# Moving steps in a hand-ordered cross-attention and ternary feed-forward kernel: value weights, weight sums, ternary tiles, H4, the second projection and the last products

## The chip, the cores and the metric

The kernel runs on one core of one Trainium2 chip. The metric is device time in microseconds (us) of one launch; lower is better. Engines are named as on the page of the profile: PE is TensorE's matmul stream and PEld its weight loads, DVE is VectorE, ACT is ScalarE, POOL is GpSimd, and SP is SyncE, which only issues DMAs here. L with a number is a line of the kernel before.

## The reference

Four sequences of 512 tokens (width 256) attend to a context of 1601 rows each, then pass a feed-forward layer whose weights are made ternary:

```python
def _ternary(w):
    scale = jnp.maximum(jnp.mean(jnp.abs(w)), 1e-08)
    return jnp.clip(jnp.round(w / scale), -1.0, 1.0)   # its value; the rest is for gradients
def xattn(Q, K, V, ..., mask):
    q = Q @ Wq + bq;  k = K @ Wk + bk;  v = V @ Wv + bv
    scores = where(mask == 0, -1e9, einsum('bqd,bkd->bqk', q, k) * 0.25)
    return einsum('bqk,bkd->bqd', softmax(scores), v) @ Wo + bo
def ffn(x, W1, b1, W2, b2):
    h = gelu(einsum('bsd,fd->bsf', x, _ternary(W1)) + b1)     # exact gelu, 1024 wide
    return einsum('bsf,df->bsd', h, _ternary(W2)) + b2
x = x + tanh(g_xattn[0]) * xattn(_layernorm(x), ctx, ctx, ..., mask)
x = x + tanh(g_ffn[0]) * ffn(_layernorm(x), W1, b1, W2, b2)
```

## The kernel before

The work is a chain of named steps for each of four sequences ("batches" in the code), written out by hand in tables. Every engine walks the same tables in the same order, each doing its share of a step, and semaphores join them. Most steps are an exchange: PE writes one of four PSUM banks (`e_ps`, used in rotation, L443-447), ACT copies the bank to SBUF as a high part (`high`, L710), and DVE writes the rest as a low part and frees the bank (`low`, L885). A step on PE therefore waits until the step four uses earlier has been freed by DVE. Products of split numbers are three matmuls (high by high, low by high, high by low).

The names: WqT, WkT, WvT transpose attention weights; M is the product of the query and key weights, Wvo that of the value and output weights (it waits until all earlier banks are free, L549), and bvo its bias row. X, C and T transpose the normalised tokens, the context, and the probabilities (T0 to T15: four per row tile of 128 tokens). Q is the tokens by M. S1 and S2 spread the mean of |W1| and of |W2| to all partitions, which gives the ternary threshold; A0 to A3 and B0 to B3 transpose W1 and W2 and turn them into ternary tiles on DVE (`take`, L900, two DVE instructions each). Scores (`scores`, L459; 16 per sequence, written N0 to N7 where the first eight of the next sequence are computed early) go to two other banks (`s_ps`); DVE adds the mask and takes the row maximum (`mask_scores`, L946), ACT takes the exponential in two shares per row tile (`exps`, L729). `attend` (L610) multiplies probabilities by context, one half of the tokens (h is 0 or 1) at a time, in 13 key steps k into `acc`; `KEY[h][k]` lists the steps that follow key step k. O0 and O1 project each half by Wvo, DVE adds it to the tokens (`attended`) and does the second layernorm, Y0 and Y1 transpose that, H0 to H7 are the first ternary product with Gelu on ACT (`hidden`, L771), and F0 to F7 the second ternary product into `acc` (`second_product`, L646). F3 and F7 end a half; DVE adds the result and SP stores 2 tiles (`store_ready`, L1097).

A sequence runs: scores 8 to 15 with T0 to T7 between them; half 0 with `KEY[0]`; half 1 with `KEY[1]`; the `TAIL` (L87). The last sequence has its own lists. Ahead of the first sequence stands a prologue (`PRO`, L73, with the first eight scores in `PRO_SCORES`). In it ACT runs the first two exponentials and the sum of |W1| when it comes to score 4 (L857-860), ahead of its part of WvT. `FIRST_KEY` (L94) places the ternary steps, which run in the first sequence only. POOL turns the second half of the mask into an additive bias (`mbias`, two tiles, L420, counted by `mask_far`); DVE's score 12 and ACT's T2 wait for both tiles, since T2 writes where the raw mask lies.

Of the kernel before, what the change touches and what calls it, by code (L numbers as in the profile page):

```python
# [75 lines left out]
PRO_SCORES = {"C3": [0], "C5": [1], "C7": [2, 3, 4], "WvT": [5], "Wvo": [6], "S1": [7]}  # L76

WARM = 9

# [2 lines left out]
KEY = [{0: ["T8"], 1: ["T11", "T10"], 2: ["T9"], 3: ["T12"], 5: ["T13", "T15"], 8: ["T14", "C0"],  # L82
        10: ["X0", "X1"], 11: ["C1"], 12: ["Q0"]},
       {1: ["C2"], 2: ["Q1", "C3", "O0"], 4: ["N0", "C4", "C5"], 5: ["N1"], 7: ["C6", "C7"], 9:
        ["N2"], 11: ["Y0"]}]
# [3 lines left out]
LAST_TAIL = ["H0", "O1", "H1", "H2", "H3", "F0", "F1", "F2", "Y1", "F3", "H4", "H5", "H6", "H7",  # L89
             "F4", "F5", "F6", "F7"]  # L90
LAST_KEY = {2: ["O0"], 9: ["Y0"]}
GELU_AT = 5

FIRST_KEY = [{2: ["A0"], 3: ["A1"], 4: ["A2"], 6: ["A3"]},  # L94
             {0: ["S2"], 3: ["B0"], 5: ["O0"], 6: ["B1"], 8: ["B2"], 10: ["B3"]}]

EXP_AT = {2: (13, 14), 3: (1, 4), 0: ("N3", "O1")}
ROUND_AT = (8, 9, 10, 11)  # L100


# [6 lines left out]

W2_SUM_AT = 11


def uses(first, last):

    def keep(names):
        return [u for u in names if not (last and u[0] in "XQCN") and not (first and u == "O0")]
    plan = {"score": dict(SCORE)}
    plan["key"] = [{k: keep(KEY[h].get(k, [])) + (FIRST_KEY[h].get(k, []) if first else [])  # L120
                    for k in range(KT)} for h in range(2)]
    if last:
        plan["key"][1] = {k: LAST_KEY.get(k, []) for k in range(KT)}
    plan["tail"] = LAST_TAIL if last else TAIL
# [58 lines left out]
def build(nc, x, ctx_in, mask, g_x, g_f, Wq, bq, Wk, bk, Wv, bv, Wo, bo, W1, b1, W2, b2, out):  # L183
    with ExitStack() as stack:
# [81 lines left out]
        w1abs = alias("w1abs", [P, FT, D], F32, pt_lo_at)  # L266
# [56 lines left out]
        def _(sp):  # L323
# [117 lines left out]
        def _(pe):  # L441
# [196 lines left out]
            def step(at, name):  # L638
                if name[0] == "N":
                    scores(at.b + 1, int(name[1:]))  # L640
                elif name[0] == "F":
                    second_product(at, int(name[1:]))
                else:
                    one(at, name)

            def second_product(at, i):  # L646

                h, g = divmod(i, 4)
                pe.wait_ge(e_free, at.use(f"H{i}") + 1)
                for f in (2 * g, 2 * g + 1):  # L650
                    for t in (2 * h, 2 * h + 1):
                        q = slice(t * P, (t + 1) * P)
                        for j, part in enumerate((pt_hi, pt_lo)):

                            ins = nc.tensor.matmul(acc[h][:, (t % 2) * D:(t % 2 + 1) * D],  # L655
                                                   part[:, f, q], w2T[:, f, :],
                                                   start=f == 0 and t % 2 == 0 and j == 0,
                                                   stop=f == FT - 1 and t % 2 == 1 and j == 1,
                                                   skip_group_check=True)
                if g == 3:  # L660
                    ins.then_inc(y_full, 1)
# [47 lines left out]
        def _(act):  # L709
# [77 lines left out]

            def batch(b):
                at = Batch(b)
                exps(b, 1, 0)  # L790
                exps(b, 1, 1)
                if at.first:
                    act.wait_ge(mask_ready, 2)
                for n in range(AHEAD, NS):
                    if at.first and n == AHEAD + 2:
                        act.wait_ge(mask_far, 2)
                    for name in at.plan["score"][n]:
                        one(at, name)
                    for share in range(2):
                        if n == EXP_AT[2][share]:  # L800
                            exps(b, 2, share)
                    if n in ROUND_AT and not at.first:
                        context_high(b, ROUND_AT.index(n))
                for h in range(2):
                    for k in range(KT):
# [6 lines left out]
                        if at.first and h == 0 and k == W2_SUM_AT:  # L812
# [11 lines left out]
            def step(at, name):  # L824
                if name[0] == "H":
                    hidden(at, int(name[1:]))
                elif name[0] not in "NF":
                    one(at, name)

            load_x(act, xl, 0, xl_loaded)  # L830
# [2 lines left out]
            for i, name in enumerate(PRO):  # L833
# [38 lines left out]
        def _(dve):  # L872
# [27 lines left out]
            def take(count, name, bank):  # L900
# [20 lines left out]
                elif kind in "AB":  # L921

                    if name == "A0":
                        dve.wait_ge(e_free, PRO.index("S1") + 1)
# [172 lines left out]
            def store_ready(at, h):  # L1097

                dve.wait_ge(x1b_ready, 2 * at.b + (h + 1))
                dve.wait_ge(y_full, 2 * at.b + (h + 1))  # L1100
                for t in (2 * h, 2 * h + 1):
                    nc.vector.scalar_tensor_tensor(
                        out=xr[:, t, :], in0=acc[h][:, (t % 2) * D:(t % 2 + 1) * D],
                        scalar=tg[:, 1:2], in1=xr[:, t, :], op0=ALU.mult,
                        op1=ALU.add).then_inc(y_taken, 1)

            def step_of(at, name):
# [97 lines left out]
```

## Time and profile before

| what | value |
|---|---|
| median of 3 runs | 318.16 us (316.93 to 318.39) |
| the profiled execution's own time | 314.07 us |
| its span, first to last instruction | 312.3 us |
| PE busy | 292.6 us (94%) |
| DVE busy | 216.2 us (69%) |
| ACT busy | 168.0 us (54%) |
| POOL busy | 66.2 us (21%) |
| granted TensorE clock | 1.000 |

The profile is that of one execution, whose own time lies 1.3% under the median of the three runs; 1.8 us of it lie outside the span. Busy times are summed per engine; a PE matmul's row ends later than the next one starts, since matmuls are pipelined, so stretches of PE are read from start to start.

### The profile page before, as it was taken

How to read it: one execution, taken by the hardware profiler on the slowest of the kernel's cores; microseconds unless marked ns; L12 is line 12 of the kernel's file. 1: busy time of each engine (PE TensorE's matmuls, PEld its weight loads, DVE VectorE, ACT ScalarE, POOL GpSimd, SP SyncE). 2: the span in 40 equal slices, each digit the busy share in tenths (PEclk: the TensorE clock that was granted, in tenths of full speed). 3: DMA queues.
4: the chain of work that ended last, by engine and by line, in shares of the span. 5: the costliest groups of instructions: out<-in, count | busy, mean ns of one | idle time of the engine just before them, and what ended most of it. 6: DMA issues, size and time to landing. Idle time of an engine off the chain costs nothing.

```text
span 312.3 us, 5730 instructions
## 1 busy us (share of the span) xinstructions
PE 292.6 (94%) x2142; PEld 281.2 (90%) x2142; DVE 216.2 (69%) x726; ACT 168.0 (54%) x329; POOL 66.2 (21%) x60
## 2 busy tenths in 40 slices
PE   7986889989979999999999999999999999999995
PEld 6775879889969999999999999999999999999884
DVE  3786379997797648967668659967768558525753
ACT  2547457363119398644129398643147597631742
POOL 1005992000010108500010109300011019101010
PEclk9999999999999999999999999999999999999999
DMA  7997006030000005600000114600000112000000
GB/s 209 365 298 261 4 3 210 10 127 0 2 0 2 15 21 169 209 3 0 2 3 1 34 38 133 212 1 2 0 2 0 36 36 68 1 2 0 2 34 34
DMA packets 18355, 19.91 MB, mean 64 GB/s; under 512 B 2708, under 2 KB 17560, under 8 KB 18328
## 3 DMA queue, kind: packets, MB, share of 16 engines
q1 hardware_dynamic: 17256, 19.02, 18.7%
q10 hardware_dynamic: 1072, 0.53, 0.7%
q8 instruction: 17, 0.28, 0.4%
q14 instruction: 10, 0.08, 0.1%
HBM read 17.45 MB, written 2.10 MB: 63 GB/s over the span
## 4 chain that ended last, share of the span: by engine, by line
PE 70%; DVE 13%; ACT 12%; issue 3%; DMA 1%; DVEq 0%
PE acc L629 20%; PE s_ps L455 18%; PE e_ps L455 13%; PE e_ps L450 12%; PE acc L655 5%; ACT e_ps L779 4%; ACT pt_hi L784 3%; ACT probs L734 2%; DMA xl<-in_x_dram 1%; DVE junk L931 1%; DVE pt_lo L1093 1%; DVE pt_lo L1082 1%; DVE xT_lo L897 1%; DVE xl L1008 1%; DVE w2T L934 1%
## 5 line engine op out<-in xcount | busy, mean ns | idle before, releaser
L629 PE MATMUL acc<-pt_hi,c_hi 128*128 128x256 f32 (+1 forms) x208 | 62.8, 302 | 0.0
L629 PE MATMUL acc<-pt_hi,c_lo 128*128 128x256 f32 (+1 forms) x208 | 58.7, 282 | 0.0
L629 PE MATMUL acc<-pt_lo,c_hi 128*128 128x256 f32 (+1 forms) x208 | 58.6, 282 | 0.0
L455 PE MATMUL s_ps<-cT_hi,qT_hi 128*128 128x400 f32 (+1 forms) x128 | 47.6, 372 | 2.7 <-DVE cmax L954 1.3
L897 DVE TENSOR_TENSOR pt_lo<-e_ps,pt_hi 128x512 fp32r<-128x512 f32 (+1 forms) x64 | 36.9, 586 | 16.6 <-ACT pt_hi L720 15.7
L720 ACT ACTIVATE pt_hi<-e_ps 128x512 fp32r<-128x512 f32 (+1 forms) x64 | 31.4, 510 | 30.0 <-PE e_ps L450 29.9
L432 POOL TENSOR_TENSOR xr<-xr,tb 128x256 f32<-128x256 f32 x16 | 11.5, 738 | 163.3 <-DVE xn L1008 163.3
L455 PE MATMUL s_ps<-cT_hi,qT_lo 128*128 128x400 f32 (+1 forms) x128 | 44.2, 345 | 0.0
L455 PE MATMUL s_ps<-cT_lo,qT_hi 128*128 128x400 f32 (+1 forms) x128 | 44.2, 345 | 0.0
L954 DVE CUSTOM_DVE_ANT_0 probs<-s_ps,mbias 128x402 f32<-128x402 f32 (+1 forms) x64 | 36.5, 570 | 6.7 <-issue 6.5
L410 POOL TENSOR_TENSOR c_lo<-raw,c_hi 128x1024 fp32r<-128x1024 f32 (+1 forms) x16 | 31.5, 2005 | 43.9 <-ACT c_hi L742 43.9
L629 PEld LDWEIGHTS acc<-pt_lo,c_hi 128*128 128x128 f32 (+1 forms) x208 | 39.7, 191 | 0.1
L629 PEld LDWEIGHTS acc<-pt_hi,c_hi 128*128 128x128 f32 (+1 forms) x208 | 39.6, 190 | 0.1
L629 PEld LDWEIGHTS acc<-pt_hi,c_lo 128*128 128x128 f32 (+1 forms) x208 | 39.4, 190 | 0.0
L734 ACT ACTIVATE probs<-probs,nmax 128x1024 f32<-128x1024 f32 (+1 forms) x32 | 30.7, 959 | 9.3 <-DVE nmax L967 9.2
L1093 DVE TENSOR_TENSOR pt_lo<-e_ps,pt_hi 128x512 fp32r<-128x512 f32 x32 | 22.1, 691 | 19.3 <-ACT pt_hi L784 19.1
L655 PE MATMUL acc<-w2T,pt_hi 128*128 128x256 f32 x128 | 32.9, 292 | 1.2 <-DVE pt_lo L1093 0.2
L779 ACT ACTIVATE e_ps<-e_ps,b1c 128x256 f32<-128x256 f32 x64 | 25.9, 447 | 14.3 <-PE e_ps L455 14.3
L450 PE MATMUL e_ps<-ident,probs 128*128 128x128 f32 (+1 forms) x208 | 31.9, 272 | 0.0
L455 PE MATMUL e_ps<-xT_hi,w1T 128*128 128x256 f32 x128 | 31.3, 283 | 0.4 <-DVE xT_lo L897 0.4
L655 PE MATMUL acc<-w2T,pt_lo 128*128 128x256 f32 x128 | 31.6, 281 | 0.0
L455 PE MATMUL e_ps<-xT_lo,w1T 128*128 128x256 f32 x128 | 31.3, 283 | 0.0
(125 smaller groups left out, 609.5 us busy)
## 6 DMA issues: line engine op xcount, KB each, us to landing
raw<-in_ctx_dram SPq DMA_DIRECT2D x4, 1536.0 KB
mask_i<-in_mask_SxS_ik_dram SPq DMA_DIRECT2D x4, 800.5 KB, 10.0
xr<-in_x_dram SPq DMA_DIRECT2D x4, 512.0 KB, 4.1
out_dram<-xr SPq DMA_DIRECT2D x8, 256.0 KB, 2.1
xl<-in_x_dram SPq DMA_DIRECT2D x3, 512.0 KB, 4.0
w1raw<-in_L_ffn_W_dram SPq DMA_DIRECT2D x1, 1024.0 KB, 9.4
w2raw<-in_L_ffn_W_dram SPq DMA_DIRECT2D x1, 1024.0 KB, 4.7
xl<-in_x_dram ACTq DMA_DIRECT2D x1, 512.0 KB, 4.5
```

The lines of the kernel that those rows point to most:

```text
L410: nc.gpsimd.tensor_tensor(c_lo[0:n, k, :], raw[0:n, k, :], f32(c_hi[0:n, k, :]), ALU.subtract).then_inc(c_split, 1)
L432: ins = nc.gpsimd.tensor_tensor(xr[:, t, :], xr[:, t, :], tb2[:], ALU.add)
L450: return nc.tensor.transpose(out_, in_, ident[0:n, 0:n])
L455: ins = nc.tensor.matmul(ps, l, r, start=start and i == 0, stop=stop and i == len(parts) - 1)
L629: ins = nc.tensor.matmul(acc[h][:, d * D:(d + 1) * D], l, r, start=k == 0 and d == 0 and i == 0, stop=k == KT - 1 and d == DC - 1 and i == ...
L655: ins = nc.tensor.matmul(acc[h][:, (t % 2) * D:(t % 2 + 1) * D], part[:, f, q], w2T[:, f, :], start=f == 0 and t % 2 == 0 and j == 0, stop ...
L720: nc.scalar.activation(pick(dst), psum_view(bank, rows, width, parts), ACT.Identity, bias=bias, scale=scale).then_inc(e_hi, 1)
L734: nc.scalar.activation(v, v, ACT.Exp, bias=nmax[:, t:t + 1], accum_out=sums[:, t, h:h + 1]).then_inc(exp_done, 1)
L779: ins = nc.scalar.activation(ps[:, j * D:(j + 1) * D], ps[:, j * D:(j + 1) * D], ACT.Gelu, bias=b1c[:, f:f + 1])
L897: ins = nc.vector.tensor_tensor(pick(dlo), ps, hi, ALU.subtract)
L954: nc.vector.tensor_tensor_reduce(probs[:, t % 2, k], s_ps[c % SB][:, 0:w], mbias[:, t, k], 1.0, MASKED, ALU.add, ALU.max, cmax[:, t % 2, c ...
L1093: nc.vector.tensor_tensor(pt_lo[dst], e_ps[at.bank(name)][:].rearrange("p (f q) -> p f q", f=2), f32(pt_hi[dst]), ALU.subtract).then_inc(e ...
```

## The change

The same instructions are issued, but for their order and for the last sequence's end:

- The first two exponentials go behind ACT's part of WvT, the next two into scores 8 and 9 of the first sequence, and the sum of |W1| into its score 10 (it now writes bf16 scratch into the space of `xn2`). S1 leaves the prologue for half 0, key step 1, and A0 to A3 stand at key steps 2, 4, 6, 9 instead of 2, 3, 4, 6.
- The sum of |W2| goes from half 0, key step 11 to half 1, key step 2; S2 from half 1, key step 0 to 4; B0 and B1 from key steps 3 and 6 to 7 and 10; B2 and B3 from key steps 8 and 10 into the tail of the first sequence, behind N4 and N5.
- In sequences 0 to 2, Y0 leaves half 1 (key step 11) for the tail, between N3 and O1, and H4 stands in front of F3.
- In the last sequence F6 and F7 are replaced by E2 and E3, which finish token tile 2 and then tile 3; tile 3 accumulates in the other `acc` bank, and each tile has a store of its own.

```diff
-       "C6", "C7", "WvT", "Wvo", "S1", "bvo"]
+       "C6", "C7", "WvT", "Wvo", "bvo"]
...
-TAIL = ["N3", "O1", "H0", "N4", "H1", "H2", "N5", "H3", "F0", "N6", "F1", "Y1", "F2", "N7", "F3",
-        "H4", "H5", "H6", "H7", "F4", "F5", "F6", "F7"]
+TAIL = ["N3", "Y0", "O1", "H0", "N4", "H1", "H2", "N5", "H3", "F0", "N6", "F1", "Y1", "F2", "N7",
+        "H4", "F3", "H5", "H6", "H7", "F4", "F5", "F6", "F7"]
...
-                for h in range(2):
-
-                    sp.wait_ge(y_taken, b * TT + 2 * h + 2)
-                    sp.dma_start(of(ov, b, "b p t d -> (b p) t d")[:, 2 * h:2 * h + 2, :],
-                                 xr[:, 2 * h:2 * h + 2, :]).then_inc(out_stored, 16)
+                for first, end in ((0, 2), (2, 3), (3, 4)) if at.last else ((0, 2), (2, 4)):
+
+                    sp.wait_ge(y_taken, b * TT + end)
+                    sp.dma_start(of(ov, b, "b p t d -> (b p) t d")[:, first:end, :],
+                                 xr[:, first:end, :]).then_inc(out_stored, 16)
...
+                apart = at.last and h == 1
+                if apart and g == 0:
+                    pe.wait_ge(y_taken, at.b * TT + 2)
...
+            def end_product(at, t):
+
+                q = slice(t * P, (t + 1) * P)
+                for i in (6, 7):
+                    pe.wait_ge(e_free, at.use(f"H{i}") + 1)
+                    for f in (2 * (i % 4), 2 * (i % 4) + 1):
+                        for j, part in enumerate((pt_hi, pt_lo)):
+                            ins = nc.tensor.matmul(y_out(at, t), part[:, f, q], w2T[:, f, :],
+                                                   start=False, stop=f == FT - 1 and j == 1,
+                                                   skip_group_check=True)
+                ins.then_inc(y_full, 1)
...
-                exps(b, 1, 0)
-                exps(b, 1, 1)
+                if not at.first:
+                    exps(b, 1, 0)
+                    exps(b, 1, 1)
...
+                        if at.first and n == FIRST_EXP_AT[share]:
+                            exps(b, 1, share)
...
+                    if at.first and n == W1_SUM_AT:
+                        sum_of_w1()
...
-                    if n == NCH:
+                    if n == NCH + 1:
                         exps(0, 0, 0)
                         exps(0, 0, 1)
-                        sum_of_w1()
```

Three places show what this does to an engine's row of instructions. L numbers in rows of the changed kernel are its own lines. The first is ACT from the end of the prologue into the first scores: `wT` is its part of WvT, `rep` its part of the bias, `tg`, `vo_hi` and `tb` follow Wvo and bvo, `pt_hi` are T0 and later. Before:

```order
L734 ACTIVATE probs,sums<-probs,nmax 128x1024
L734 ACTIVATE probs,sums<-probs,nmax 128x577
L761 ACTIVATE w1abs,wsum<-w1raw 128x2048
L838 ACTIVATE wT<-e_ps 128x512
L754 ACTIVATE rep<-ones,bvc 128x128 x2
L862 ACTIVATE tg<-graw 128x2
L720 ACTIVATE vo_hi<-e_ps 128x512
L864 ACTIVATE tb_75<-tb_75,tg 128x256
L866 ACTIVATE tb_74<-tb_74,tg 128x256
L734 ACTIVATE probs,sums<-probs,nmax 128x1024
L734 ACTIVATE probs,sums<-probs,nmax 128x577
L720 ACTIVATE pt_hi<-e_ps 128x4x128 x3
```

The same place of the changed kernel:

```order
L871 ACTIVATE wT<-e_ps 128x512
L782 ACTIVATE rep<-ones,bvc 128x128 x2
L761 ACTIVATE probs,sums<-probs,nmax 128x1024
L761 ACTIVATE probs,sums<-probs,nmax 128x577
L894 ACTIVATE tg<-graw 128x2
L747 ACTIVATE vo_hi<-e_ps 128x512
L896 ACTIVATE tb_75<-tb_75,tg 128x256
L898 ACTIVATE tb_74<-tb_74,tg 128x256
L747 ACTIVATE pt_hi<-e_ps 128x4x128
L761 ACTIVATE probs,sums<-probs,nmax 128x1024
L747 ACTIVATE pt_hi<-e_ps 128x4x128
L761 ACTIVATE probs,sums<-probs,nmax 128x577
```

The exponentials and the sum no longer stand ahead of `wT`; the second pair stands between the first `pt_hi`, and `w1abs` comes behind the third of them, just past this piece.

The second place is DVE at the end of half 1 of the first sequence: `junk` and `w2T` make one ternary tile, `xT_lo` is Y0's low part, `pt_lo<-acc` the low part of the attention result that O1 needs, and `probs,cmax` is the masking of N3. Before:

```order
L931 TENSOR_SCALAR junk<-e_ps,thr 128x512
L934 SCALAR_TENSOR_TENSOR w2T<-e_ps,thr,junk 128x512
L897 TENSOR_TENSOR xT_lo<-e_ps,xT_hi 128x2x256
L1082 TENSOR_TENSOR pt_lo<-acc,pt_hi 128x2x256
L883 MEMSET gate 128x1
L954 ISA probs,cmax<-s_ps,mbias 128x399
L954 ISA cmax 128x1
L960 TENSOR_REDUCE smax<-cmax 128x1
L967 TENSOR_SCALAR nmax<-smax,r 128x1
L1042 SCALAR_TENSOR_TENSOR xr<-e_ps,gain,xr 128x256 x2
```

The same place of the changed kernel:

```order
L963 TENSOR_SCALAR junk<-e_ps,thr 128x512
L966 SCALAR_TENSOR_TENSOR w2T<-e_ps,thr,junk 128x512
L1114 TENSOR_TENSOR pt_lo<-acc,pt_hi 128x2x256
L915 MEMSET gate 128x1
L986 ISA probs,cmax<-s_ps,mbias 128x399
L986 ISA cmax 128x1
L992 TENSOR_REDUCE smax<-cmax 128x1
L999 TENSOR_SCALAR nmax<-smax,r 128x1
L929 TENSOR_TENSOR xT_lo<-e_ps,xT_hi 128x2x256
L1074 SCALAR_TENSOR_TENSOR xr<-e_ps,gain,xr 128x256 x2
```

The tile above `pt_lo` is B1 now where it was B3, and `xT_lo` has moved behind `nmax`. The third place is DVE in the tail of the first sequence: the two `pt_lo` rows are the low parts of H0 and H1, the masking between them is N4, and what follows H1 is the last part of the second layernorm (`xn`). Before:

```order
L1093 TENSOR_TENSOR pt_lo<-e_ps,pt_hi 128x2x256
L883 MEMSET gate 128x1
L954 ISA probs,cmax<-s_ps,mbias 128x402
L954 ISA cmax 128x1
L1093 TENSOR_TENSOR pt_lo<-e_ps,pt_hi 128x2x256
L995 TENSOR_TENSOR rt<-rs 128x4
L996 TENSOR_TENSOR rt<-rt,scaled 128x4
L1001 SCALAR_TENSOR_TENSOR rt<-rt 128x4
L1003 SCALAR_TENSOR_TENSOR rs<-rt,rs 128x4
L1008 TENSOR_SCALAR xn_65<-xr,mv,rs 128x256 x2
```

The same place of the changed kernel:

```order
L1125 TENSOR_TENSOR pt_lo<-e_ps,pt_hi 128x2x256
L915 MEMSET gate 128x1
L986 ISA probs,cmax<-s_ps,mbias 128x402
L986 ISA cmax 128x1
L963 TENSOR_SCALAR junk<-e_ps,thr 128x512
L966 SCALAR_TENSOR_TENSOR w2T<-e_ps,thr,junk 128x512
L1125 TENSOR_TENSOR pt_lo<-e_ps,pt_hi 128x2x256
L1027 TENSOR_TENSOR rt<-rs 128x4
L1028 TENSOR_TENSOR rt<-rt,scaled 128x4
L1033 SCALAR_TENSOR_TENSOR rt<-rt 128x4
L1035 SCALAR_TENSOR_TENSOR rs<-rt,rs 128x4
L1040 TENSOR_SCALAR xn_65<-xr,mv,rs 128x256 x2
```

A ternary tile (B2) now stands between N4's masking and H1's low part; B3 stands likewise between N5's masking and H3's low part.

## Rows read from the trace of the kernel before

**Rows 1.** Windows by stage: busy us and instructions of PE, PEld, DVE, ACT, POOL.

```profile
50.63:69.69 19.06, 17.65 (x143) 16.80 (x143) 17.55 (x51) 9.30 (x17) 0.00 (x0) 1.00 0.25 86
69.69:92.93 23.24, 21.03 (x161) 20.37 (x160) 19.19 (x58) 6.02 (x13) 1.42 (x2) 1.00 0.00 1
92.93:115.30 22.37, 22.12 (x169) 21.70 (x170) 14.24 (x48) 16.33 (x32) 1.44 (x2) 1.00 0.04 13
```

**Rows 2.** Waits of PE: who waited for whom, us in total, times, longest.

```profile
PE e_ps L554 <- ACT wT L838: 4.5, 2, 3.7
PE e_ps L455 <- DVE pt_lo L1082: 3.6, 4, 2.2
```

**Rows 3.** The chain that ended last, prologue: start us, us, what.

```profile
27.84 2.00 ACT probs L734 x4
29.84 1.89 ACT w1abs L761 x2
32.35 1.98 PE e_ps L554 x8
```

**Rows 4.** Timeline, end of prologue: PE's score 5 and ACT's part of WvT.

```profile
27.29 0.45 PE L455 MATMUL s_ps<-cT_hi,qT_hi 128*128 128x400 f32 x1
...
31.64 0.58 ACT L838 ACTIVATE wT<-e_ps 128x512 f32<-128x512 f32 x1
```

**Rows 5.** Timeline of POOL: the two far tiles of the mask's bias.

```profile
26.89 11.22 POOL L420 TENSOR_SCALAR mbias<-mask_i 128x1601 bf16<-128x1601 int32 x2 [25.40 <-DVE r L1019]
```

**Rows 6.** Timeline of DVE: score stage and half 0, first sequence.

```profile
41.14 0.69 DVE L897 TENSOR_TENSOR pt_lo<-e_ps,pt_hi 128x512 fp32r<-128x512 f32 x1 [2.95 <-ACT pt_hi L720]
41.76 0.57 DVE L954 CUSTOM_DVE_ANT_0 probs<-s_ps,mbias 128x402 f32<-128x402 f32 x1
...
43.36 0.69 DVE L897 TENSOR_TENSOR pt_lo<-e_ps,pt_hi 128x512 fp32r<-128x512 f32 x1
...
63.65 0.74 DVE L931 TENSOR_SCALAR junk<-e_ps,thr 128x512 bf16<-128x512 f32 x1
64.42 0.75 DVE L934 SCALAR_TENSOR_TENSOR w1T<-e_ps,thr,junk 128x512 fp32r<-128x512 f32 x1
66.79 1.29 DVE L897 TENSOR_TENSOR xT_lo<-e_ps,xT_hi 128x512 fp32r<-128x512 f32 x2 [0.42 <-ACT xT_hi L720]
```

**Rows 7.** Timeline, first sequence, half 1's end: attention's low part, then O1.

```profile
92.10 0.68 DVE L1082 TENSOR_TENSOR pt_lo<-acc,pt_hi 128x512 fp32r<-128x512 f32 x1
92.93 0.36 PE L455 MATMUL e_ps<-vo_hi,pt_hi 128*128 128x256 f32 x1 [2.21 <-DVE pt_lo L1082]
```

**Rows 8.** Timeline, second sequence: attention's low part, O1, and the maximum of N3.

```profile
161.14 0.69 DVE L1082 TENSOR_TENSOR pt_lo<-acc,pt_hi 128x512 fp32r<-128x512 f32 x1
161.98 0.36 PE L455 MATMUL e_ps<-vo_hi,pt_hi 128*128 128x256 f32 x1 [0.40 <-DVE pt_lo L1082]
162.63 0.27 DVE L967 TENSOR_SCALAR nmax<-smax,r 128x1 f32<-128x1 f32 x1
```

**Rows 9.** Timeline, second sequence: Gelu of H4 and H5, low part of H7, F7.

```profile
177.09 0.81 ACT L779 ACTIVATE e_ps<-e_ps,b1c 128x256 f32<-128x256 f32 x2 [3.36 <-PE e_ps L455]
178.43 0.81 ACT L779 ACTIVATE e_ps<-e_ps,b1c 128x256 f32<-128x256 f32 x2
182.57 0.69 DVE L1093 TENSOR_TENSOR pt_lo<-e_ps,pt_hi 128x512 fp32r<-128x512 f32 x1 [0.64 <-ACT pt_hi L784]
183.31 0.38 PE L655 MATMUL acc<-w2T,pt_hi 128*128 128x256 f32 x1
```

**Rows 10.** The end: F7's first matmul, DVE's last results, SP's last store.

```profile
307.59 0.38 PE L655 MATMUL acc<-w2T,pt_hi 128*128 128x256 f32 x1
308.91 0.88 DVE L1102 SCALAR_TENSOR_TENSOR xr<-acc,tg,xr 128x256 f32<-128x256 f32 x2 [1.37 <-PE acc L655]
309.81 0.37 SPq L383 DMA_DIRECT2D out_dram<-xr  x1
```

**Rows 11.** DMA issues: count, KB each, median us from issue to landing.

```profile
out_dram<-xr SPq DMA_DIRECT2D x8, 256.0 KB, 2.1
```

More of the change, by code:

```diff
@@ L73 @@
 PRO = ["WqT", "WkT", "M", "X0", "X1", "UB", "C0", "C1", "Q0", "Q1", "C2", "C3", "UC", "C4", "C5",
-       "C6", "C7", "WvT", "Wvo", "S1", "bvo"]
-PRO_SCORES = {"C3": [0], "C5": [1], "C7": [2, 3, 4], "WvT": [5], "Wvo": [6], "S1": [7]}
+       "C6", "C7", "WvT", "Wvo", "bvo"]
+PRO_SCORES = {"C3": [0], "C5": [1], "C7": [2, 3, 4], "WvT": [5], "Wvo": [6], "bvo": [7]}
 WARM = 9
@@ L84 @@
        {1: ["C2"], 2: ["Q1", "C3", "O0"], 4: ["N0", "C4", "C5"], 5: ["N1"], 7: ["C6", "C7"], 9:
-        ["N2"], 11: ["Y0"]}]
-TAIL = ["N3", "O1", "H0", "N4", "H1", "H2", "N5", "H3", "F0", "N6", "F1", "Y1", "F2", "N7", "F3",
-        "H4", "H5", "H6", "H7", "F4", "F5", "F6", "F7"]
+        ["N2"]}]
+TAIL = ["N3", "Y0", "O1", "H0", "N4", "H1", "H2", "N5", "H3", "F0", "N6", "F1", "Y1", "F2", "N7",
+        "H4", "F3", "H5", "H6", "H7", "F4", "F5", "F6", "F7"]
+FIRST_TAIL = ["N3", "Y0", "O1", "H0", "N4", "B2", "H1", "H2", "N5", "B3", "H3", "F0", "N6", "F1",
+              "Y1", "F2", "N7", "H4", "F3", "H5", "H6", "H7", "F4", "F5", "F6", "F7"]
 LAST_TAIL = ["H0", "O1", "H1", "H2", "H3", "F0", "F1", "F2", "Y1", "F3", "H4", "H5", "H6", "H7",
-             "F4", "F5", "F6", "F7"]
+             "F4", "F5", "E2", "E3"]
 LAST_KEY = {2: ["O0"], 9: ["Y0"]}
 GELU_AT = 5
-FIRST_KEY = [{2: ["A0"], 3: ["A1"], 4: ["A2"], 6: ["A3"]},
-             {0: ["S2"], 3: ["B0"], 5: ["O0"], 6: ["B1"], 8: ["B2"], 10: ["B3"]}]
-EXP_AT = {2: (13, 14), 3: (1, 4), 0: ("N3", "O1")}
+FIRST_KEY = [{1: ["S1"], 2: ["A0"], 4: ["A1"], 6: ["A2"], 9: ["A3"]},
+             {4: ["S2"], 5: ["O0"], 7: ["B0"], 10: ["B1"]}]
+EXP_AT = {2: (13, 14), 3: (1, 4), 0: ("Y0", "O1")}
+FIRST_EXP_AT = (8, 9)
+W1_SUM_AT = 10
 ROUND_AT = (8, 9, 10, 11)
@@ L108 @@
 LAST_LN2_TAIL = ("O1", "H1", "H2")
-W2_SUM_AT = 11
+W2_SUM_AT = 2
 def uses(first, last):
@@ L123, in uses @@
         plan["key"][1] = {k: LAST_KEY.get(k, []) for k in range(KT)}
-    plan["tail"] = LAST_TAIL if last else TAIL
+    plan["tail"] = LAST_TAIL if last else FIRST_TAIL if first else TAIL
     order = sum(plan["score"].values(), [])
@@ L128, in uses @@
     order += plan["tail"]
-    return plan, [u for u in order if u[0] not in "NF"]
+    return plan, [u for u in order if u[0] not in "NFE"]
 FIRST_PLAN, FIRST = uses(True, False)
@@ L265, in build @@
         rep = alias("rep", [P, 2, DC, P], F32, w1T_at + 3 * DC * D * 4)
-        w1abs = alias("w1abs", [P, FT, D], F32, pt_lo_at)
+        w1abs = alias("w1abs", [P, FT, D], BF16, xn2_at)
         w1raw = alias("w1raw", [P, FT, D], F32, w12_at)
@@ L311, in key_tiles, with y_out @@
             return slice(4 * piece, min(4 * piece + 4, KT)), P if piece < 3 else KREM
+        def y_out(at, t):
+            if at.last and t == TT - 1:
+                return acc[0][:, 0:D]
+            return acc[t // 2][:, (t % 2) * D:(t % 2 + 1) * D]
         block = stack.enter_context(nc.Block())
@@ L642, in step @@
                     second_product(at, int(name[1:]))
+                elif name[0] == "E":
+                    end_product(at, int(name[1:]))
                 else:
@@ L653, in second_product @@
                         for j, part in enumerate((pt_hi, pt_lo)):
-                            ins = nc.tensor.matmul(acc[h][:, (t % 2) * D:(t % 2 + 1) * D],
-                                                   part[:, f, q], w2T[:, f, :],
-                                                   start=f == 0 and t % 2 == 0 and j == 0,
+                            ins = nc.tensor.matmul(y_out(at, t), part[:, f, q], w2T[:, f, :],
+                                                   start=f == 0 and j == 0 and
+                                                   (apart or t % 2 == 0),
                                                    stop=f == FT - 1 and t % 2 == 1 and j == 1,
@@ L661, in second_product @@
                     ins.then_inc(y_full, 1)
+            def end_product(at, t):
[4 more added lines that the diff above has]
+                        for j, part in enumerate((pt_hi, pt_lo)):
+                            ins = nc.tensor.matmul(y_out(at, t), part[:, f, q], w2T[:, f, :],
+                                                   start=False, stop=f == FT - 1 and j == 1,
+                                                   skip_group_check=True)
+                ins.then_inc(y_full, 1)
             def batch(b):
@@ L747, in sum_of_w2 @@
                 act.wait_ge(w2_loaded, 16)
+                act.wait_ge(wsum_ready, 1)
                 nc.scalar.activation(w2abs[:], w2raw[:], ACT.Abs,
@@ L811, in batch @@
                             step(at, name)
-                        if at.first and h == 0 and k == W2_SUM_AT:
+                        if at.first and h == 1 and k == W2_SUM_AT:
                             sum_of_w2()
@@ L826, in step @@
                     hidden(at, int(name[1:]))
-                elif name[0] not in "NF":
+                elif name[0] not in "NFE":
                     one(at, name)
@@ L923, in take @@
                     if name == "A0":
-                        dve.wait_ge(e_free, PRO.index("S1") + 1)
+                        dve.wait_ge(e_free, Batch(0).use("S1") + 1)
                     elif name == "B0":
@@ L1095, in hidden_low, with store_ready @@
                     f32(pt_hi[dst]), ALU.subtract).then_inc(e_free, 1)
-            def store_ready(at, h):
+            def store_ready(at, h, count, tiles):
                 dve.wait_ge(x1b_ready, 2 * at.b + (h + 1))
-                dve.wait_ge(y_full, 2 * at.b + (h + 1))
-                for t in (2 * h, 2 * h + 1):
+                dve.wait_ge(y_full, 2 * at.b + count)
+                for t in tiles:
                     nc.vector.scalar_tensor_tensor(
-                        out=xr[:, t, :], in0=acc[h][:, (t % 2) * D:(t % 2 + 1) * D],
-                        scalar=tg[:, 1:2], in1=xr[:, t, :], op0=ALU.mult,
+                        out=xr[:, t, :], in0=y_out(at, t), scalar=tg[:, 1:2], in1=xr[:, t, :], op0=ALU.mult,
                         op1=ALU.add).then_inc(y_taken, 1)
@@ L1114, in step_of @@
                     attended(at, i)
+                elif kind == "E":
+                    store_ready(at, 1, i, (i,))
                 elif kind != "F":
@@ L1117, in step_of @@
                 elif i % 4 == 3:
-                    store_ready(at, i // 4)
+                    h = i // 4
+                    store_ready(at, h, h + 1, (2 * h, 2 * h + 1))
             def second_ln(at, h):
```

2 lines of the change are left out of this document (1 added, 1 removed).

## The prediction

> **What bounds the kernel now.** I read first where PE waits. PE is busy for nearly all of the span at full clock, so time can only come out of its waits or out of work of its own, and the change takes almost none of the latter. Two groups of waits hold what can be had [rows 2]: Wvo's product waits once for 3.7 us for ACT's copy of WvT, and O1 waits four times for DVE's low part of the attention result, 3.6 us in all and 2.2 in the first sequence alone. The chain then says why Wvo is late: ACT runs two exponentials (2.00) and the sum of |W1| (1.89) ahead of the copy, and Wvo follows it at 32.35 [rows 3]. The windows by stage give what stands behind these waits: in half 0 of the first sequence DVE is busy 17.55 of 19.06 us, so DVE is that stage's bound; in half 1 19.19 of 23.24, with PE at 21.03; in the tail PE has 22.12 of 22.37 and DVE only 14.24 [rows 1]. Time that is saved early is kept through a stage only if the engine that binds the stage starts earlier.
>
> **The change part by part.** All sums are against the profiled execution's own 314.07 us.
>
> *Prologue.* With the exponentials and the sum behind it, the copy of WvT no longer waits for 3.89 us of ACT work and starts at about 31.64 − 3.9 = 27.7 [rows 3, 4], 0.4 behind the start of score 5. PE then reaches Wvo when score 5 is done, six matmuls from 27.29, about 1.1 us: Wvo starts at 28.4 instead of 32.35, **−3.96**, and its wait is gone.
>
> *Where the ACT work goes.* The first two exponentials follow the copy, 28.5 to 30.5, in time for T0, which PE reaches at 37.43 − 4.0 = 33.4. The next two stand between T0 and T2's copies. T2 itself can't come earlier than POOL's second bias tile, at 26.89 + 11.22 = 38.1 [rows 5], since it writes where the raw mask lies. Before, T2's low part on DVE, the third such row, stands at 43.36, behind T0's and T1's low parts and two maskings from 41.14 on [rows 6]. Now these four are done while POOL still runs, so T2's copy goes at 38.2 and its low part at 38.8, −4.5. The sum of |W1| (1.89) then stands on ACT behind T2 and holds T3's copy until 40.6; of the 4.5 it takes back 0.3 to 0.6, and DVE ends the score stage 3.9 to 4.2 earlier.
>
> *Half 0.* DVE is the bound and its work is the same, plus 0.3 of threshold steps for S1, which came in the prologue before. The ternary tiles A0 to A3 (0.74 and 0.75 each, 1.52 from the first to the end of the second [rows 6]) only trade places. Its last step ahead of Q0 is the low part of X1; X0's and X1's end at 66.79 + 1.29 = 68.08 [rows 6], and half 1 begins at 69.69 [rows 1]. I carry **−4.2** to that point; DVE's earlier start bounds it at 3.9 to 4.5, less the 0.3.
>
> *Half 1.* Here DVE's queue loses B2 and B3 (2 × 1.52) and Y0's low part (0.69), 3.7 in all, ahead of the attention's low part. PE loses only B2's and B3's transposes, about 0.36 each, as Y0 still stands ahead of O1. Before, O1 starts at 92.93 after 2.21 of waiting for a low part that began at 92.10 [rows 7]. PE can thus come to O1 2.21 + 0.72 = 2.93 earlier beyond the 4.2, and DVE 3.7. I leave a wait of 0.2, half of the 0.40 with which the second sequence's O1 still waits though it has no ternary tiles [rows 8]: −2.75, so O1 starts at about 86.0, **−7.0**. S2 needs the sum of |W2|; its load is issued after the |W1| sum has freed the space and the raw weights are copied, and by my count it stands ready some 6 us ahead of S2.
>
> *First tail.* The removed work comes back. PE issues B2's and B3's transposes (0.72). On DVE each ternary tile (1.52) stands ahead of a low part: H1's and H3's. DVE has room over the stage (14.24 + 3.04 + 0.69 = 18.0 of 22.4 us [rows 1]), but not at each place: PE's four banks turn in order, and the step behind H2 needs the bank that B2 holds. I charge a wait of 1.0 at H3, two thirds of one tile, and 0.15 at H0 for Y0's low part, now late. N7 then stands 5.1 earlier. With H4 ahead of F3, ACT's Gelu of H4 starts one F step earlier, about 0.95; but a Gelu row takes 1.34 from start to start (177.09 to 178.43 [rows 9]) against 0.95 of a PE step, F3 now stands between H4 and H5, and so only about 0.4 reaches F7. The next sequence begins 7.0 − 0.72 − 1.15 + 0.4 − 0.1 for roundings: **−5.4**.
>
> *Sequences 1 and 2.* No ternary work. O1 starts 0.83 after its low part's start (161.14 to 161.98 [rows 8]); without Y0's low part in front it starts up to 0.40 sooner. But Y0's low part now stands behind the maximum of N3 (162.63 + 0.27, less the 0.4), so it starts at 162.4 to 162.5, and H0, which needs it, 0.83 later: H0 gains 0.25 of the 0.40. The front of F7 hangs on ACT's chain of Gelus (H7's low part at 182.57 waited for ACT, F7 follows at 183.31 [rows 9]), so H4's earlier place gives 0.4 here too. 0.65 for each of two sequences: **−1.3**.
>
> *The end.* F7 starts at 307.59, two results follow from 308.91 (0.88 for both), the store is issued at 309.81 [rows 10] and lands 2.1 later [rows 11]. Now E2 ends tile 2 ahead of E3, so one result is done earlier, but PE does the same matmuls, and tile 3's result alone still follows the last of them: half of E3 (8 matmuls) waits for nothing, and its end is where F7's was. The last issue moves by 0.1 later by my count (a tile's result begins after all 16 matmuls instead of lying beside the other's). Whether a store of half the size lands sooner no row shows, as all eight have 256 KB [rows 11]: its bounds are 0 and, if landing were in proportion, −1.05. I take **+0.1**, the price of a store that lands as late as the shown ones, and −0.9 as the other end.
> The Trainium skill ("DMA: Bandwidth & Descriptors", Anatomy of one DMA) puts about 2.0 us of a transfer down as fixed and the rest as bytes over 436 GB/s. That fit is of the path that GpSimd issues, and this store is SP's. By it a store of 128 KB would land 0.3 sooner, an estimate, and the end would be −0.2 instead of +0.1.
>
> **Sum.** −5.4 − 1.3 + 0.1 = **−6.6**: 307.5 us for an execution like the profiled one. That one lies under the median of the three shown, which is 318.16; the same difference there gives **311.5**.
>
> **The rivals.** *A, the forecast*: its own range, from the bounds above (0.3 either way for the score stage, 0.5 for O1 and H3, 0.3 for the tails of two sequences, the store), is 309.7 to 313. *B, the ternary tiles cost in full in the tail*: B2 and B3 each hold PE for 1.52 at H2 and H3 and later maskings stack up behind them, 3.0 + 0.7 in place of the 1.9 that I charged; N7's exponentials come late as well. −6.6 + 1.8 = −4.8, 313.4, and 315 if T0's exponentials then wait too. For it: DVE is served in order, and a low part behind a tile has no way around; against: DVE's total in that stage. *C, more gain*: the waits at O1 and H3 vanish and the Gelu chain gives its whole 0.95 in each tail, −6.6 − 1.2 − 1.6 = −9.4, 308.8. Against it: Gelu's 1.34 a step.
>
> *D, POOL gives it back*, the other side. T0's and T1's low parts and two maskings (0.69 + 0.57 each [rows 6], 2.5 together) ran after POOL's bias tiles and now run beside them, as do four more reads by ACT. If DVE's work holds POOL up, the tile that frees T2 comes later by up to as much, and everything behind it by the same: 2.5 would leave −4.1, 314.1. No change needs 5 to 6.6 us of delay, slower more than 8.2 (the gain and the 1.6 that a measurement resolves), thus a tile that ends after 46. The trace's two tiles took 11.22 together with DVE at work beside them [rows 5] and so speak against much of it.
> The Trainium skill ("SBUF — State Buffer", Who interferes with whom) says that a DVE instruction with at most one SBUF input, outside the two-port modes, does not hold up GpSimd, and one with two does; the four read one operand from PSUM, and by that rule POOL would not be delayed. No row here settles it. *E*: the exponentials, now close to T0 and the first score of the next stage, hold T1 or T2's copies up past POOL's tiles by more than the prologue's 3.96, as they stand between them on one queue. Two of them took 2.00 [rows 3]; with T0's and T1's copies they end at about 37.4 when they start at 34, ahead of POOL's 38.1. They would have to be late by some 5 us; then nothing is gained early and 318 stays.
>
> **How the numbers follow.** This kernel's runs can't tell 0.5% (1.6 us) from no change. Chances: A 0.63, B 0.17, C 0.07, D with a moderate delay 0.04, all of them faster by more than that (0.91); no change 0.05 (D or E), slower 0.04 (D). The likeliest is 311.5. B's and D's cases up to 315 and the better half of A and C's down to 309.0 are taken in; what is left out is the rest of C, D's larger delays and E, under 2 in 10. So 309.0 to 315.0; faster means under 316.6.
>
> **What would show it.** Right: Wvo at 28.4 with no wait; POOL's tiles still at 11.2 together, T2's copy at 38.2; half 1 begins at 65.5; O1 at 86 with under 0.5 of waiting; PE waits about 1 us at H2 or H3 for a ternary tile; the second sequence's T0 at 110; H0 of later sequences waits 0.2 for Y0's low part. Wrong: PE waits elsewhere in the score stage for T3's low part; the second sequence begins after 112, with waits for ternary tiles of 3 us; POOL's tiles end past 40.

## The result and the profile after

The changed kernel takes 307.05 us in the median of four executions (306.99 to 307.12); the kernel before took 317.55 beside it (316.66 to 318.39). The ratio is 0.967, with a 95% interval of 0.9637 to 0.9702: 10.5 us faster, where 6.6 were forecast, and under the lower end of the range (309.0).

The profiled executions differ by much less: 314.07 before, 307.12 after, 6.95 us, and their spans by 7.0. So the forecast for an execution like the profiled one, 6.6, was 0.4 short, and the other 3.5 us of the gain lie between the profiled execution of before and its median. The views of the changed kernel show the first part. The windows answer to [rows 1] (half 0, half 1, first tail; busy us and instructions of PE, PEld, DVE, ACT, POOL, then the granted clock):

```profile
46.20:65.28 19.08, 18.15 (x146) 17.03 (x145) 18.45 (x58) 8.07 (x16) 2.49 (x4) 1.00 0.42 142
65.28:85.86 20.58, 20.12 (x153) 19.51 (x152) 15.82 (x53) 7.28 (x13) 1.43 (x2) 1.00 0.00 1
85.86:109.91 24.05, 23.25 (x177) 22.55 (x178) 17.43 (x53) 16.70 (x33) 1.43 (x2) 1.00 0.04 12
```

Half 0 takes as long as before and begins 4.43 earlier; half 1 is 2.66 shorter, the first tail 1.68 longer. PE's waits answer to [rows 2]:

```profile
PE e_ps L465 <- DVE pt_lo L1114: 1.0, 2, 0.6
PE e_ps L564 <- ACT wT L871: 0.7, 1, 0.7
PE e_ps L465 <- DVE xT_lo L929: 0.7, 2, 0.4
PE e_ps L465 <- DVE w2T L966: 0.7, 1, 0.7
```

The two long pauses of PE are gone: the 3.7 ahead of Wvo, and the 2.2 ahead of the first O1, which now waits under 0.5. (The 0.7 left at L564 belongs to M, the other product on that line, and was there before.) The places that the forecast named, in the timelines (start us, us, engine, line):

```profile
26.86 11.22 POOL L430 TENSOR_SCALAR mbias<-mask_i 128x1601 bf16<-128x1601 int32 x2 [25.37 <-DVE r L1051]
27.45 0.60 ACT L871 ACTIVATE wT<-e_ps 128x512 f32<-128x512 f32 x1 [1.55 <-PE e_ps L460]
28.45 1.89 PE L564 MATMUL e_ps<-wraw,wT 128*128 128x256 f32 x8
38.11 0.60 ACT L747 ACTIVATE pt_hi<-e_ps 128x512 fp32r<-128x512 f32 x1 [1.07 <-PE e_ps L460]
85.86 0.36 PE L465 MATMUL e_ps<-vo_hi,pt_hi 128*128 128x256 f32 x1 [0.46 <-DVE pt_lo L1114]
94.39 0.39 PE L465 MATMUL e_ps<-xT_hi,w1T 128*128 128x256 f32 x1 [0.68 <-DVE w2T L966]
109.91 0.27 PE L460 MATMUL e_ps<-ident,probs 128*128 128x128 f32 x1
178.31 0.60 PE L460 MATMUL e_ps<-ident,probs 128*128 128x128 f32 x4
300.91 0.39 PE L685 MATMUL acc<-w2T,pt_hi 128*128 128x256 f32 x1 [0.59 <-DVE pt_lo L1125]
```

In order: POOL's two tiles take 11.22 as before [rows 5]; the copy of WvT stands at 27.45, Wvo at 28.45, T2's copy at 38.11, O1 at 85.86; H3 waits for a ternary tile; the second sequence's T0 is at 109.91, the third's at 178.31; and the half of E2 that needs H7 is at 300.91, where F7 was at 307.59 [rows 10]. The end behind it:

```profile
out_dram<-xr SPq DMA_DIRECT2D x7, 256.0 KB, 2.1
out_dram<-xr SPq DMA_DIRECT2D x2, 128.0 KB, 1.7
```

A store of half the size lands 0.4 sooner, and the span ends 4.4 behind 300.91 where it ended 4.7 behind F7.

### The profile page after: what moved, and what is told of

Its sections match the earlier page's. It is cut to its first block, busy times and chain, and to the rows that moved or that the text cites. A ratio compares the mean times of both kernels' runs of the same rounds, so it can differ in the third digit from the quotient of the medians.

```text
span 305.3 us, 5734 instructions
## 1 busy us (share of the span) xinstructions
PE 293.2 (96%) x2142; PEld 281.4 (92%) x2142; DVE 216.4 (71%) x726; ACT 168.5 (55%) x329; POOL 66.2 (22%) x60
## 4 chain that ended last, share of the span: by engine, by line
PE 71%; DVE 14%; ACT 9%; issue 4%; DMA 1%; DVEq 0%
PE s_ps L465 20%; PE acc L639 20%; PE e_ps L465 13%; PE e_ps L460 11%; PE acc L670 5%; ACT e_ps L807 4%; ACT pt_hi L812 3%; DVE junk L963 2%; DMA xl<-in_x_dram 1%; DVE pt_lo L1125 1%; DVE pt_lo L929 1%; DVE stats L1004 1%; DVE w1T L966 1%; DVE xl L1040 1%; DVE w2T L966 1%
## 5 line engine op out<-in xcount | busy, mean ns | idle before, releaser
L670 PE MATMUL acc<-w2T,pt_hi 128*128 128x256 f32 x120 | 30.4, 289 | 0.5 <-DVE pt_lo L1125 0.2
L670 PE MATMUL acc<-w2T,pt_lo 128*128 128x256 f32 x120 | 29.6, 281 | 0.0
```

The source lines that it names most:

```text
L670: ins = nc.tensor.matmul(y_out(at, t), part[:, f, q], w2T[:, f, :], start=f == 0 and j == 0 and (apart or t % 2 == 0), stop=f == FT - 1 an ...
```

## The experiments

Times of before beside each run come from the same chip. The experiments ran on three chips; the executions of before with the same mean clock have medians on them that differ by about 0.3 us at most.

**1. The kernel before once more**, unchanged.

> The kernel before, unchanged, to see where its timed executions (316.7 to 318.4 us) lose more than the profiled one did (314.07). Theory L (a late load): the sum of |W1| waits for its load in most executions and the profiled one caught an early landing; then a trace of about 317 us shows ACT waiting 2.5 to 4 us for w1raw ahead of L761, and Wvo starts at 35 to 36 instead of 32.35, with the rest unchanged. Rival S (elsewhere): Wvo starts at 32.35 again and the 3 us appear in a later stage, as waits of PE or DVE that the profiled execution did not have. Rival P (the occasion): the times of this run centre on 314 and nothing is to be found in it.

317.06 us in 12 executions (315.37 to 319.32), and a profile of one of 316.85. No theory is right as it was put. Wvo starts at 32.35 again and the sum of |W1| waits for nothing, so L falls; the occasion alone (P) falls too, since the times do not centre on 314. The 2.8 us do appear behind the prologue, but not as waits, as S had it: PE's own work gets longer. Windows from WvT to T0 and around O1:

```profile
26.85:32.35 5.50, 1.79 (x11) 1.41 (x10) 1.89 (x10) 4.51 (x8) 5.47 (x1) 1.00 0.56 191
32.35:37.43 5.08, 5.08 (x18) 4.37 (x19) 0.82 (x3) 1.53 (x5) 5.08 (x2) 0.66 0.00 0
...
88.00:94.00 6.00, 4.33 (x34) 4.00 (x32) 5.78 (x17) 1.20 (x2) 1.43 (x2) 1.00 0.00 0
94.00:97.50 3.50, 2.97 (x14) 3.00 (x15) 1.35 (x7) 2.00 (x4) 0.00 (x0) 0.51 0.02 5
```

The column behind the five engines is the granted clock. It is 1.00 in the windows of the two pauses and 0.66 and 0.51 in those behind them, which hold a stretch at 0.50: 1.2 instead of 2.4 GHz. Narrower windows put the fall 0.2 us behind Wvo's first matmul and, for O1, at 94.0, still in the pause and 0.5 us ahead of the first matmul. What runs in the two stretches, Wvo's group and O1's first matmul:

```profile
32.35 3.58 PE L554 MATMUL e_ps<-wraw,wT 128*128 128x256 f32 x8 [3.71 <-ACT wT L838]
35.38 0.81 PE L455 MATMUL s_ps<-cT_hi,qT_hi 128*128 128x400 f32 x1
...
94.53 0.55 PE L455 MATMUL e_ps<-vo_hi,pt_hi 128*128 128x256 f32 x1 [2.20 <-DVE pt_lo L1082]
```

Wvo's group of eight rows takes 3.58 where the first profile had 1.98 [rows 3]. S1 behind it stands 1.7 later than there; O1 then takes 2.70 instead of 1.51 (94.53 to H0 at 97.23), 1.2 more: together the 2.8. The spread of the executions follows the mean clock. Of 28 in this and the unchanged kernel's runs beside it (a 29th, 321.11 us at 0.981, lies 2.5 above its group, for a reason that no run here shows):

```
mean clock       executions   us
1.000                1        314.10
0.992                7        315.37 to 315.69
0.986 to 0.989       9        316.79 to 317.29
0.981 to 0.984       9        317.82 to 318.64
0.978 to 0.979       2        319.31 to 319.32
```

From here theory G: PE's two pauses cost more than their length, because in most executions the clock falls around their end and the work behind them runs at the lower level.

**2. The old prologue in the changed kernel.**

```diff
-       "C6", "C7", "WvT", "Wvo", "bvo"]
+       "C6", "C7", "WvT", "Wvo", "S1", "bvo"]
...
-                    if n == NCH + 1:
+                    if n == NCH:
                         exps(0, 0, 0)
                         exps(0, 0, 1)
+                        sum_of_w1()
...
```

A0 to A3, the second pair of exponentials and the scratch of the sum go back to their old places with it.

> The changed kernel with its prologue and score stage as before: the first two exponentials and the sum of |W1| ahead of the copy of WvT, S1 in the prologue, A0 to A3 at their old places; the rest as changed. From the two traces the prologue's part is worth 4.4 us at the start of half 1 (69.69 to 65.28), so 311.4 us for executions like the profiled ones. Theory L: executions scatter as those of before do, by 1 us and more, and lie 2.5 to 4 us higher: 314 to 315.5. Rival S (the extra loss is in a stage behind): 311 to 312, all within 0.3 us of each other.

313.33 us (313.07 to 313.89), clock 0.995 in three of four: between the two forecasts, 1.9 above what the traces at full clock give. Its profile shows 0.71 behind Wvo's pause (here the fall comes 1.2 us behind Wvo's first matmul) and 1.00 around O1, which stands at 91.87 and waits only 0.46 in this kernel:

```profile
32.35:38.30 5.95, 5.89 (x23) 5.53 (x24) 1.55 (x7) 1.58 (x5) 5.95 (x3) 0.71 0.00 0
85.00:93.00 8.00, 7.54 (x58) 7.28 (x57) 7.47 (x28) 1.36 (x3) 1.43 (x2) 1.00 0.00 0
```

**3. Only the pauses of the kernel before, filled.** The work that waits is left where it was; PE runs matmuls that nobody reads. First ahead of Wvo alone, then ahead of the first O1 too.

```diff
+                    if name == "WvT":
+                        fill(16)
+
+            def fill(n):
+                for _ in range(n):
+                    nc.tensor.matmul(acc[0][:, 0:P], ident[:], ones[:], start=True, stop=True)
...
+                    if at.first and name == "N3":
+                        fill(10)
```

> The kernel before with 16 idle-time matmuls (ones by identity into the free accumulator bank, results never read) on PE between score 5 and Wvo, where it waits 3.7 us for ACT. Nothing that others wait for is moved. Theory G (the granted clock): after that wait the clock falls to 1.2 GHz for 3.4 us in some executions, which costs 1.7 us there, and after O1's 2.2 us wait it does so again, 1.1 us; the fill removes the first: executions lie between 314.1 and 315.6, about 1.5 to 2 us under those of before, with the O1 stretch still low in some. Rival S2 (the extra loss is something else, for instance a slower transfer, and the clock only goes along with it): median 317 as before, or 0.2 more for the fill.

> The kernel before with the 16 matmuls ahead of Wvo and 10 more between N3 and O1 of the first sequence, so that PE has neither of its two long pauses. Theory G: every execution at 314.0 to 314.4 us and clock 1.00, the profiled execution's time, 3 us under the median of before, although the kernel does more work and nothing on its critical chain is earlier. Rival S2: 317 as before.

One fill: 315.01 us (313.59 to 315.52), in two groups, four executions at 313.6 to 313.9 with a clock of 0.997 to 1.000 and six at 315.0 to 315.5 with 0.993 to 0.995. Both fills: 313.84 us (313.61 to 313.89, six executions), against 316.85 for before beside it; the ratio is 0.9908 (0.9875 to 0.9941). More work in PE, and 3.0 us faster. The shortest times lie 0.1 to 0.5 us under those that theory G expected, for a reason that is not shown. The windows of the first, whose profile is of an execution of the group above 315, and then of the second:

```profile
32.35:37.43 5.08, 5.08 (x27) 4.72 (x28) 2.16 (x11) 1.47 (x5) 5.08 (x2) 1.00 0.00 0
88.00:92.00 4.00, 2.56 (x19) 2.23 (x17) 3.93 (x10) 1.20 (x2) 1.28 (x2) 1.00 0.00 0
92.00:97.50 5.50, 4.74 (x25) 4.77 (x26) 3.38 (x14) 3.74 (x7) 0.00 (x0) 0.69 0.01 3
```

```profile
32.35:37.43 5.08, 5.08 (x27) 4.72 (x28) 2.10 (x11) 1.52 (x5) 5.08 (x2) 1.00 0.00 0
88.00:94.00 6.00, 6.00 (x49) 5.87 (x48) 5.58 (x15) 1.38 (x3) 1.36 (x2) 1.00 0.01 3
94.00:97.50 3.50, 3.50 (x29) 3.50 (x28) 2.69 (x13) 3.47 (x6) 0.00 (x0) 1.00 0.00 0
```

With one fill the clock stays up behind Wvo and falls behind O1 (0.69); with both it stays at 1.00. Wvo and O1 start where they did, at 32.34 and 92.86 (each of the 16 matmuls has two rows):

```profile
28.47 3.73 PE L610 MATMUL acc<-ones,ident 128*128 128x128 f32 x32
...
92.86 0.36 PE L455 MATMUL e_ps<-vo_hi,pt_hi 128*128 128x256 f32 x1
```

The other explanation, S2 (the loss is something else and the clock only goes along with it), is out.

**4. The old prologue, filled**, in the changed kernel: experiment 2 with the 16 matmuls.

> The changed kernel with the old prologue (the run that took 313.3 us in place of the 311.4 which the traces at full clock gave), and 16 idle-time matmuls on PE between score 5 and Wvo, their results never read. Theory G: the pause ahead of Wvo no longer lowers the clock, so all executions lie at 311.2 to 311.7 us at a clock of 1.00, and the prologue's order itself is worth 4.4 us, the rest of the 6.3 between that run and the changed kernel being the clock's. Rival (the 1.9 us are the old prologue's own, for instance through DVE's later start in half 0): 313.3 again.

311.35 us (311.21 to 311.46), clock 1.00 in all four. Of the 6.3 us that the old prologue costs, 4.3 are its order and 2.0 the clock; the three runs behind these differences were not on one chip.

**5. Parts of the change undone, one at a time.** B2 and B3 back in half 1 (B0 to B3 at key steps 6, 8, 10, 11):

> The changed kernel with B2 and B3 in half 1 again (B0 to B3 at key steps 6, 8, 10, 11, the last behind key step 11). Theory: the tail then lacks 2 x 0.36 of transposes and the 1.0 wait at H3, 1.7 to 1.9 in all, but O1 waits again for the attention's low part behind two more ternary tiles, 2.5 to 3.0 us: 0.7 to 1.3 us slower than the changed kernel's 307.05, 307.7 to 308.4. Rival (DVE has room in half 1, O1's wait was Y0's doing): O1 waits under 1 us and the time falls by 1 us or more, to 306 or less.

309.39 us (308.65 to 311.02). At a clock of 1.00 it is 308.65 and 308.70, 1.6 more than the changed kernel, above the 0.7 to 1.3 expected; the other two executions, at 0.994 and 0.989, take 310.07 and 311.02. O1 waits 2.81 us and starts 3.52 later; the tail takes back 1.8 of it (the second sequence's T0 stands at 111.61 instead of 109.91).

Y0 back in half 1, then F3 in front of H4, then F6 and F7 with one store (of each edit the line that says it):

```diff
-        ["N2"]}]
+        ["N2"], 11: ["Y0"]}]
...
```

> The changed kernel with Y0 in half 1, key step 11, again in the first three sequences. The forecast gave the move 0.25 in each of sequences 1 and 2 and, in the first, part of the 0.7 that Y0's low part held up the attention's low part: 0.9 to 1.2 in all, 308.0 to 308.3, by the chip at full clock. Theory G adds: O1's wait in the first sequence grows from 0.7 to about 1.4, not long enough for a fall of the clock, so all executions within 0.3 us. Rival (the move gives nothing, as H0 takes back what O1 gains): 307.0 to 307.2.

```diff
-        "H4", "F3", "H5", "H6", "H7", "F4", "F5", "F6", "F7"]
+        "F3", "H4", "H5", "H6", "H7", "F4", "F5", "F6", "F7"]
...
```

> The changed kernel with F3 in front of H4 again in the first three sequences. The forecast gave H4's earlier place 0.4 us in each tail: 1.2 in all, 308.2 to 308.3. The traces of before and after show F5's 0.33 gone and 0.06 of F7's start, 0.39 a tail, so the same number. Rival (the DVE row ahead of H4 in the first tail hides it there): 0.8, 307.85.

```diff
-             "F4", "F5", "E2", "E3"]
+             "F4", "F5", "F6", "F7"]
...
```

> The changed kernel with F6 and F7 at the end of the last sequence and one store for both tiles. In the traces the end beyond the start of F6/E2 is 0.3 us shorter after the change, and 128 KB stores land in 1.7 instead of 2.1 us. Theory: 0.3 us slower, 307.35. Rival (the last product's order costs as much as the smaller store gives): within 0.1 of 307.05.

Y0 back: 307.96 us (307.90 to 308.07), 0.9 for the three sequences: by its trace 0.54 in the first, 0.09 and 0.21 in the next two. F3 first: 308.20 (308.14 to 308.50), 1.15; by its trace 0.32, 0.31 and 0.37. The old end: 307.49 (307.35 to 307.80), 0.4, a little more than expected. The prices of the parts need not add up to 7.0: Y0 and the ternary tiles, for one, stand ahead of the same low part. O1 of the first sequence, with B2 and B3 back and then with Y0 back:

```profile
89.38 0.36 PE L465 MATMUL e_ps<-vo_hi,pt_hi 128*128 128x256 f32 x1 [2.81 <-DVE pt_lo L1114]
```

```profile
86.40 0.36 PE L465 MATMUL e_ps<-vo_hi,pt_hi 128*128 128x256 f32 x1 [1.06 <-DVE pt_lo L1114]
```

**6. B2 and B3 further back in the tail.** First so that PE needs none of their banks soon.

```diff
-FIRST_TAIL = ["N3", "Y0", "O1", "H0", "N4", "B2", "H1", "H2", "N5", "B3", "H3", "F0", "N6", "F1",
+FIRST_TAIL = ["N3", "Y0", "O1", "H0", "N4", "H1", "H2", "N5", "B2", "H3", "F0", "N6", "B3", "F1",
               "Y1", "F2", "N7", "H4", "F3", "H5", "H6", "H7", "F4", "F5", "F6", "F7"]
...
```

In this kernel and the next each F step of the first sequence also waits for its ternary tile.

> The changed kernel with B2 and B3 further back in the first tail: B2 between N5 and H3, B3 between N6 and F1, where PE's next steps need no PSUM bank of theirs; F2 and F3 wait for the tiles. Theory: the wait of 0.95 us at H3 (DVE at B2's tile) vanishes and none of its size takes its place, since DVE has 4 us to spare in that stage: 306.0 to 306.2. Rival (DVE's order then delays H3's low part, or F2 waits for the tile): 306.8 to 307.3.

307.07 us (306.94 to 307.13), no gain: the theory falls. H3's wait is gone, H3 starts 1.4 earlier, and H4 starts where it did. Here are H4 and the busy times from H0's low part to there, of this kernel:

```profile
100.89 0.36 PE L465 MATMUL e_ps<-xT_hi,w1T 128*128 128x256 f32 x1 [0.78 <-DVE xT_lo L929]
```

```profile
91.66:100.70 9.04, 8.45 (x63) 8.02 (x61) 8.76 (x26) 4.51 (x10) 1.43 (x2) 1.00 0.00 0
```

DVE is busy 8.76 of 9.04 us. H4 waits for Y1's low part, the last of this row, and a tile costs 1.5 there wherever it stands ahead of that low part. So B3 went behind Y1 (and B2 stayed between N5 and H3).

> The changed kernel with B2 between N5 and H3 and B3 behind Y1 in the first tail. Theory D: with the tiles at other places ahead of Y1 the time did not move (307.07), because DVE works without a pause from H0's low part to Y1's, which H4 waits for; the tiles' 3 us lie on that row whatever their place. With B3 behind Y1, Y1's low part comes 1.5 us earlier, PE is the bound again and H4 starts about 1.0 earlier: 305.9 to 306.2. Rival (the row is pushed on: N7's masking and F3's wait for the tile take it back): 306.8 to 307.2.

306.03 us (305.73 to 306.34), ratio to before 0.9673 (0.9626 to 0.9720): as theory D of this run had it (DVE's row sets H4), 1.0 under the changed kernel and the fastest of all. The same stretch, where PE is now busy throughout:

```profile
91.66:100.70 9.04, 9.04 (x70) 8.99 (x69) 8.77 (x26) 4.48 (x10) 1.43 (x2) 1.00 0.00 0
```

## Why the prediction was wrong

**The step that failed** is the last of the sum: "That one lies under the median of the three shown, which is 318.16; the same difference there gives 311.5." The 4.1 us between the profiled execution and the median were taken for a constant that the change leaves alone. They went with PE's two long pauses, which the change removes: in the profile of 316.85 us the work behind the pauses lost 2.8 us at the lower clock, and with both pauses filled no execution of six was above 313.89. The changed kernel's median lies 0.07 under its profiled execution, where 4.0 above it were forecast. The forecast for an execution like the profiled one, 307.5, was 0.4 off the measured 307.12. With the rows at hand the spread would have been a reason to ask: the three executions lay 2.9 to 4.3 us over a profile with a clock of 1.000, and [rows 2] had the two pauses. A sixth case, the loss goes with the pauses and all executions come to 307, belonged among the rivals.

**Shown, for the clock:** it falls around the end of these pauses (experiments 1 and 2), without them it stays up though nothing else is moved (3 and 4), and the time follows. Filling alone brought back 3.0 us: on that occasion the median of before lay 2.8 above 314.07, so it was the whole loss. The Trainium skill ("TensorE: Matmul & The Clock Gate", Part 1: The HAM clock gate) says that the gate sets TensorE's rate by how busy it has lately been, with 1.2 and 2.4 GHz as its two states, and that the same kernel meets it differently from run to run. The runs here agree: with the pause ahead of O1 as the only long one left, the executions of one kernel fall into two groups about 1.5 us apart, and in the profiled execution, one of the longer group, the clock behind that pause is 1.2 GHz (0.50 from 93.0 to 96.0).

**Point by point, by the trace.** Wvo: forecast 28.4, found 28.45. Start of half 1: −4.2 forecast, −4.41 found. O1: −7.0 and −7.07, with the wait under 0.5. Second sequence: −5.4 and −5.39. Sequences 1 and 2 together: −1.3 and −1.27. H4's place was priced at 0.4 a tail and gives 1.15 for three. POOL was not held up, so D is out: its tiles took 11.22 as before, while DVE's work beside them rose from 4.60 to 6.86 us. The Trainium skill's rule ("SBUF — State Buffer", Who interferes with whom) that the prediction set beside D forecast no delay for these DVE instructions, and the trace agrees.

The end was forecast at +0.1 and is −0.3: the smaller store lands 0.4 sooner, a price for which the rows of before had only bounds. The estimate of 0.3 from the Trainium skill's fit ("DMA: Bandwidth & Descriptors", Anatomy of one DMA), which the prediction named, was nearer than the 0 that it took.

**Right in size, wrong in cause:** the first tail. A wait of 1.0 at H3 was charged, and H3 does lose about 0.95 behind B3's transposes, until DVE is done with B2's tile. But without that wait the time is the same (experiment 6). What the tiles cost there is DVE's row up to Y1's low part; the prediction had counted DVE's room over the whole stage and not up to the point where PE next needs it. In the changed kernel DVE's row ends about level with PE at H4, so the tiles cost there little more than the wait at H3, and the 1.8 us more of rival B did not come.

**Open:** which executions get the lower clock was not steered, only counted. With 0.5 and 1.1 us of pause ahead of O1 (the changed kernel, and Y0 back) the mean clock was 0.999 or 1.000 in all four executions each; what lies between 1.1 and 2.2 was not run. Whether the executions of before at 0.981 and under lose a third stretch at another place was not profiled; no execution of six lost one once both pauses were filled.

## What to carry to other kernels

Before a profiled time is set against a median, look at the spread and at the granted clock of each execution: if the profile is the fastest of them, something in the slower ones is missing from the rows, and a change may remove it. A long pause of PE costs more than its length when the clock falls around its end; filling it with matmuls that nobody reads is a test of a few lines, and, where the pause can't be removed, it can be a gain (3.0 us here). Count the room of an engine up to the next point where another waits for it, not over a stage.

## What the runs showed of the hardware

- The clock fell near the end of a pause, between 0.5 us ahead of the next matmul (O1 in experiment 1) and 1.2 us behind it (Wvo in experiment 2), so what pays is the next work: Wvo's group took 3.58 instead of 1.98 us.
- Pauses of 3.7 us ahead of Wvo were followed by a lower mean clock in all four executions of experiment 2; with the 2.2 us ahead of O1 as the only long pause it was six of ten, with 2.8 us two of four. The fall does not always come: three executions of before kept a mean clock of 0.997 to 1.000 through both pauses (313.74, 314.07 and 314.10 us).
- Stores of 128 KB landed in 1.7 us and those of 256 KB in 2.1.
